# Order of the first weight parts and gathers, and the gap that loads the second expert, in a fused scan and mixture-of-experts kernel on eight cores

### Which function is being tuned?

```python
xn = _layernorm(x)
# attention part: a recurrence over the tokens
u  = xn @ Wi.T + bi ;  sp = xn @ Ws.T + bs
state = tanh(state @ A.T + u_t @ B.T) + sp_t        # token by token
attn  = (state @ C.T) @ Wo.T + bo
# ffn part: 8 experts, top 2 of each token, H = I = 1024
top_vals, top_idx = top_k(xn @ router_weight, 2); scores = softmax(top_vals)
gu = xn @ gate_up_proj[e] + bias ; gate, up = gu[..., ::2], gu[..., 1::2]
act = (clip(up) + 1) * min(gate, 7) * sigmoid(1.702 * min(gate, 7))
out = sum over e of w[t, e] * (act @ down_proj[e] + bias[e])
y = x + attn + out
```

### What was edited?

Part 1 of expert 0 is no longer loaded beside the stores of the rows but after them, part 0 is issued after the last input tile instead of the last but one, and parts 3 and 4 are issued after the first two gathers and the first loads of parts 0 and 1. In the keys, `lo` is raised from at least 1 to at least min(max(`n0`, 1), 2), so that an expert first used in pair 2 or later is loaded in gap 2 at the earliest. VectorE has one more small operation and two more waits for it.

```diff
-            g.wait_ge(s_x[15], 16)
+            g.wait_ge(s_x[16], 16)
             spec_load(0)
-            g.wait_ge(s_x[16], 16)
-            spec_load(1)
...
             g.wait_ge(s_xsB, 64)
             g.wait_ge(s_xsC, 16 * (NMC - 4))
+            spec_load(1)
             spec_load(2)
-            spec_load(3)
             g.wait_ge(s_tok, 1)
             gather(0)
             gather(1)
-            spec_load(4)
             g.wait_ge(s_lt0, 1)
             first_load(0)
             first_load(1)
+            spec_load(3)
+            spec_load(4)
             gather(2)
             gather(3)
             spec_load(5)
...
-            cE, ne, nS, lo, n0, fv = (e8[:, k, :] for k in range(6))
+            cE, ne, nS, lo, n0, fv, n2 = (e8[:, k, :] for k in range(7))
...
-                then(v.tensor_scalar(lo, lo, 1.0, None, ALU.max))
+                then(v.tensor_scalar(n2, n0, 2.0, 1.0, ALU.min, ALU.max))
                 v.tensor_scalar(mm2[:, 0, :], mm2[:, 0, :], 1000.0, None, ALU.mult)
-                v.tensor_scalar(fv, fv, -1000.0, 1000.0, ALU.mult, ALU.add)
+                then(v.tensor_scalar(fv, fv, -1000.0, 1000.0, ALU.mult, ALU.add))
+                then(v.tensor_tensor(lo, lo, n2, ALU.max))
                 then(v.tensor_tensor(n0, n0, lo, ALU.subtract))
```

### What did one profiled run look like?

One profiled execution on the slowest core, in us unless ns is written; L12 is line 12 of the kernel. 1 busy time (PEld: TensorE's weight loads), 2 busy tenths in 40 slices (PEclk: granted clock), 3 DMA queues, 4 the chain that ended last, 5 costly groups with the idle time before them and its releaser, 6 DMA issues.

```text
span 723.2 us, 12537 instructions; the slowest of 8 cores (683.2 to 723.2 us)
## 1 busy us (share of the span) xinstructions
PE 562.8 (78%) x3225; PEld 277.9 (38%) x3225; DVE 331.0 (46%) x731; ACT 217.1 (30%) x381; POOL 323.8 (45%) x328
## 2 busy tenths in 40 slices
PE   0558656797898888999899988967899899853771
PEld 0554322343444444444344444423344444321220
DVE  4934636264454354455253455451554465401342
ACT  2875401133322332334334332321223232320000
POOL 0000456353644554555454564552455554337520
PEclk9999768799999999999999999997999999995897
DMA  8998997927997959459489892997491441139998
GB/s 245 283 229 190 137 170 116 154 47 155 176 173 140 173 123 199 97 86 189 92 159 164 169 164 60 191 159 135 90 228 31 86 105 31 31 89 285 334 379 351
DMA packets 60333, 116.02 MB, mean 160 GB/s; under 512 B 32176, under 2 KB 35504, under 8 KB 54896
## 3 DMA queue, kind: packets, MB, share of 16 engines
q0 software_dynamic: 45152, 74.92, 57.5%
q1 hardware_dynamic: 14976, 40.11, 16.3%
q10 hardware_dynamic: 144, 0.19, 0.1%
HBM read 598.31 MB, written 22.81 MB: 859 GB/s over the span
## 4 chain that ended last, share of the span: by engine, by line
PE 34%; DMA 26%; issue 14%; DVE 9%; another core or an unknown queue 7%; POOL 4%; ACT 3%; SPq 2%; DVEq 1%; ACTq 0%; POOLq 0%
PE pb L591 16%; DMA wall<-W,ltI 14%; PE pb L610 13%; DMA xt<-xm 4%; DMA xn_rows<-xn 3%; POOL wall L310 3%; DMA xr<-xm 3%; PE ptr L559 2%; DVE tmp L866 2%; DMA wall<-W 2%; SPq L383 2%; PE ptr L550 1%; DVE yo L926 1%; ACT tmp L1013 1%
## 5 line engine op out<-in xcount | busy, mean ns | idle before, releaser
L310 POOL DMA_INDIRECT wall<-W,ltI x228 | 230.2, 1010 | 253.0 <-DVE tmp L872 86.7
L591 PE MATMUL pb<-wall,xT 128*128 x1248 | 299.1, 390 | 28.9 <-DMA wall<-W,ltI 19.3
L591 PEld LDWEIGHTS pb<-wall,xT 128*128 128x128 bf16 x1248 | 120.4, 100 | 165.4 <-issue 49.9
L610 PE MATMUL pb<-wall,aT 128*128 x624 | 141.9, 382 | 10.2 <-ACT out L1025 5.2
L866 DVE TENSOR_TENSOR tmp<-pb,wall 128x512 bf16<-128x512 f32 x78 | 53.5, 687 | 147.2 <-PE pb L591 123.6
L610 PEld LDWEIGHTS pb<-wall,aT 128*128 128x128 bf16 x624 | 59.7, 98 | 77.7 <-issue 14.3
L1025 ACT ACTIVATE out<-pb,tkw 128x512 bf16<-128x512 f32 x78 | 54.0, 693 | 58.1 <-PE pb L610 57.0
L1009 ACT ACTIVATE gw<-prec 128x64 bf16<-128x64 f32 x96 | 21.4, 223 | 153.5 <-PE prec L496 106.0
L1019 ACT COPY aT<-ptr 128x1024 bf16<-128x1024 bf16 x39 | 39.5, 1012 | 91.5 <-PE ptr L559 71.0
L875 DVE TENSOR_TENSOR tmp<-tmp 128x512 bf16<-128x512 bf16 x78 | 32.8, 420 | 69.7 <-ACT tmp L1013 58.9
L872 DVE TENSOR_TENSOR tmp<-pb,wall 128x512 bf16<-128x512 f32 x78 | 53.3, 684 | 20.7 <-PE pb L591 17.5
(11 more groups left out here) (167 smaller groups left out, 411.3 us busy)
## 6 DMA issues: line engine op xcount, KB each, us to landing
pair_rows<-out SPq DMA_DIRECT2D x39, 256.0 KB
xt<-xm SPq DMA_DIRECT2D x16, 512.0 KB, 15.1
xr<-xm SPq DMA_DIRECT2D x16, 512.0 KB
y<-yo SPq DMA_DIRECT2D x16, 512.0 KB, 16.5
wall<-W POOLq DMA_DIRECT2D x4, 1152.0 KB, 24.4
xn_rows<-xn SPq DMA_DIRECT2D x16, 256.0 KB, 23.0
wall<-W,ltI POOLq DMA_INDIRECT x228
wall<-W POOLq DMA_DIRECT2D x2, 1024.0 KB, 13.8
```

What stands on the lines that cost most here:

```text
L310: g.indirect_dma_start(out=dst, out_offset=None, in_=src, in_offset=bass.IndirectOffsetOnAxis(ap=idx, axis=0), bounds_check=top, oob_is_er ...
L591: ins = t.matmul(bank[:], xT[:, b % 4, dc, :], weights(b, o_w[k], dc), start=(dc == 0), stop=(dc == NDC - 1))
L610: ins = t.matmul(pb[4 + b % 2][:], aT[:, b % 2, fc, :], weights(b, o_w[4 + h], fc), start=(fc == 0), stop=(fc == NDC - 1))
```

### How fast was the old version?

| what | value |
|---|---|
| time, median of 3 runs | 724.8 us (723.01 to 740.35) |
| profiled execution: its time, and span of its slowest core | 724.82 us, 723.2 us (core 1) |
| spans of the eight cores | 704.1, 723.2, 710.0, 719.1, 709.5, 686.5, 683.2, 699.3 us |
| TensorE busy | 562.8 us (78%) |
| GpSimd's DMA queue, share of 16 engines' span | 57.5% |
| indirect weight loads (L310, `wall<-W,ltI`) | 228 issues, 1010 ns each on GpSimd |
| chain that ended last | PE 34%, DMA 26%, issue 14% |

### What happened to the run time?

Run time went up by 2.0%.

The changed kernel took 741.1 us (median; 734.76 to 819.68) against 724.84 us: a ratio of 1.0204, 95% interval 1.0117 to 1.0291. It became slower; whether by more than 2%, the interval leaves open.

What follows compares the result with a forecast made beforehand. From 70 to 200 us the DMA was taken to bound the kernel, TensorE waiting for weight parts. 11 us gained less 5 of new waits, with 1 for the clock, gave 7 us: 724.8 becomes 717.5 us, range 709 to 727.

Steps and rivals of the forecast that it cites:

- the new order of the first loads: At the start: first gate near 91 us instead of 100.22, second half's gate still at 108 to 111; gain nothing.
- a gain of 11 us in pair 1: Pair 1's waits of 6.55 and 4.62 us for expert 1's first parts both go once its load is put off.
- 1 us for the clock: Over the kernel: 1 us gained from the clock after fewer holes.
- what is lost early stays: After 200 us TensorE works nearly without a stop, so what is gained early should stay to the end.
- the hole: At the start, in the load queue: a new hole of some 3 us, second half's gate at 108 to 111 us.
- The idle DMA that was to take some of the price: From 150 to 160 us the DMA was only 0.22 busy, so it takes some of pair 2's added loads.
- The way to the other side: Put-off loads pile up on expert 2's; pairs 2 and 3 wait over 16 us together, and the time is 731 us.

Runs made afterwards that it cites:

- e4_formal_ahead: The changed kernel with parts 2's and 3's formal loads issued before expert 0's part 5 (part 2's also before part 4); 736.59 us, ratio 1.0143 against the kernel before.

### Why was the prediction wrong?

The forecast was 717.5 us; the kernel took 741.1. The prediction had put the new order of the first loads at nothing, the loads put off to gap 2 at a gain of 11 us in pair 1 and a price of 5 in pairs 2 and 3, and added 1 us for the clock. In fact each half of the change costs about 1%, as running each by itself shows: with the new order alone 735.4 us (ratio 1.011, 1.0041 to 1.0179), with the new keys alone 732.2 us (1.0093, 1.0048 to 1.0137); their product is the 1.0204 of the whole, closer than the intervals warrant. When pair 3 starts, the average core is 18.1 us late: 7.3 with the order alone, 11.7 with the keys alone.

Right were three things: the first gate product started at 91.38 us on core 1 (forecast: near 91, for 100.22), pair 1's weight waits went, and on the average core what is lost early stays (18.1 us at pair 3, 17.2 at pair 19).

**Cause 1: the new order leaves a hole in GpSimd's DMA queue, and expert 0's weights end later.** The rows were stored 6.3 us sooner, where some 5 us was forecast. But part 1 now crosses behind them, and as later parts landed 5.7 and 7.1 us apart, that gain is about spent (an estimate); what is left is the hole. Parts 3 and 4 wait behind the routing's indices, which came only 3 us sooner (forecast: by as much as the rows), two gathers and four formal loads (indirect loads that fetch nothing here but are counted): issued at 78.86 to 86.30 us, while the queue ran dry (DMA share 0.13 from 85 to 90 us, where it was 1.11), in all some 5 us without transfers. The last part landed at 113.67 us for 107.45, and pair 0's second half, which stands behind it in the queue, started at 113.66 for 108.93. The prediction saw the hole, took it for some 3 us, expected that start at 108 to 111 us and concluded that this half brings about nothing. The failing step is that the new order was put at nothing: with it alone pair 3 came 7.3 us late on average and the kernel took 1.011 times as long. In five kernels with the new order GpSimd goes on behind the last part at 115.7 to 117.5 us on average, in three with the old order at 108.7 to 111.5.

With the two formal loads that pair 0 waits for put ahead of the last part, and the old keys, pair 0 no longer waited long, but pair 1 still started at 135.4 us (average of four cores) as with the new order alone (135.8); the wait moved to the next loads of the queue. So the late end of the queue costs the time there, through whatever stands behind it. In the whole change gap 1 fetches nothing, and pair 0's formal loads are what stands behind it: put ahead, they let pair 3 start at 195.1 us for 201.6. No run closed the hole and kept the rest of the order, so that the late end comes from the hole is read from the trace.

**The gain of 11 us in pair 1 was mis-sized: it was some 5 us, and 2 in the whole change.** Both weight waits of core 1's pair 1 went, as forecast (6.55 and 4.62 us). But 4.0 us of waiting for the transposed tokens stood beneath them, 2.6 to 6.3 us on all eight cores. From the start of pair 0's second half to that of pair 2, with both waits in between, the average core took 45.8 us before, 40.8 with the keys alone and 43.8 in the changed kernel: 5.0 and 2.0 us gained. The prediction took a wait's length for its worth.

**Cause 2: eight parts in gap 2, not six, on most cores.** The prediction expected 4 to 6 us of new waits in pairs 2 and 3, from core 1's trace. Core 1 did wait 2.63 and 4.00 us in pair 2, though its pair 2 took 35.3 us for 26.1. Six other cores waited 8 to 14 us at one product there, and the average pair 2 took 40.6 us for 25.4. The keys say why: expert 2's first gap is half of one more than expert 1's first block, rounded down, which is 2 where expert 1 begins at block 4 and 3 where it begins at block 5. On the six cores expert 2's parts 0 and 1 share gap 2 with expert 1's six. With the lower bound of the first gap raised from 2 to 3, which takes those two out, core 6's wait fell from 13.86 to 4.15 us, and with the new keys alone the same edit lets pair 3 start at 185.9 us instead of 195.2 on average. The failing step is reading the price from one core, one of the two with the mild case: with six parts in gap 2 everywhere, under the keys alone, pair 2 took 31.7 us on average, a price of 6 us that uses up the gain of some 5; with eight on six cores it took 39.7.

The idle DMA that was to take some of the price (0.22 busy from 150 to 160 us) was filled on core 1 (0.93 after). But it was there on two cores only. In the kernel before, the same window of cores 4 and 6:

```profile
150.00:160.00 10.00, 9.91 (x57) 4.79 (x57) 6.92 (x17) 4.24 (x12) 5.84 (x7) 1.00 0.17 17
150.00:160.00 10.00, 10.00 (x63) 5.15 (x64) 2.96 (x6) 4.32 (x10) 6.83 (x7) 1.00 0.91 168
```

On the six cores the share was 0.77 to 0.94. And the change opened a larger idle stretch ahead of it: on core 1 0.27 from 112 to 130 us and 0.28 to 150, where expert 1's first three parts crossed before. A pair was taken to last some 22 us; pair 2 took 24.0 to 29.7 us before. Nor did the 1 us for the clock come, an estimate of the author's that no run shows: core 1's mean granted clock was 0.937 before and 0.931 after.

The way to the other side that the prediction named, put-off loads piling up on expert 2's, with waits over 16 us and 731 us, was this one: core 6 waited 13.86 and 3.61 us in pair 2. Its 731 us is near what the keys alone took; that the order would add as much again was not foreseen.

Not settled: how the slowest core's time follows from pair 3. With the new keys alone and the bound at 3, the average core's span fell to 711.2 us (717.2 without), yet the time stayed at 739.7. So the eight parts explain the average core's delay, but are not shown to set the time. Core 1, mostly among the slowest, has six parts in gap 2 with either bound; its median span was 719.1 us before, 729.2 with the keys alone and 732.0 with the bound at 3. It loses after pair 3 what it had not lost there: with the bound at 3 its pair 3 starts at 189.4 us for 190.3 before, its pair 19 at 631.0 for 621.3. No run took that stretch apart. With the formal loads ahead in the changed kernel pair 3 came 6.5 us sooner, but the ratio of 1.0143 (1.0075 to 1.021) overlaps the 1.0204 of the whole change.

### What carries over to other kernels?

Before moving a load out of a crowded stretch, ask when the queue next runs dry: here two transfers were put behind an engine's wait of 12.36 us for the routing's indices, some 5 us went by without transfers, and the last part landed 6.2 us later. Removing a wait gives back only what the next wait behind it leaves (here some 5 us of the 11 forecast), so look for the second-latest arrival before you sum. Where loads depend on data, read the price on every core, not the slowest: here two of eight had the mild case, and the trace came from one of them.

### What did the runs show of the hardware that was not expected?

In the changed kernel the signal of an indirect load that fetches nothing came in the order of its queue. Pair 0's second half waits for part 2's formal load, which stands behind part 5. On cores 0 to 7 TensorE went on from that wait at 112.35, 113.66, 112.02, 114.05, 114.12, 112.53, 114.60 and 113.81 us; GpSimd, waiting for part 5 itself, went on at 112.41, 113.67, 111.98, 114.10, 114.14, 112.53, 114.64 and 113.81 us, within 0.06 us of it. On core 1 the formal load had been issued at 91.75 and 93.05 us, 20.6 us before TensorE went on, and part 5 at 90.64. Issued ahead of parts 4 and 5 instead (e4_formal_ahead), at 88.30 and 89.59 us, it let the same product start at 100.92 us without a wait for weights, while part 4, issued behind it at 90.57, landed only at 105.48. What makes the signal wait is not shown.

In pair 0's second half VectorE and ScalarE have a stall whose cause the profile does not show. On core 1 of the changed kernel, in VectorE's timeline:

```profile
121.27 0.69 DVE L861 COPY xT<-ptr 128x1024 bf16<-128x1024 bf16 x1 [0.69 <-PE ptr L549]
125.79 0.69 DVE L872 TENSOR_TENSOR tmp<-pb,wall 128x512 bf16<-128x512 f32 x1 [3.83 <-remote]
```

ScalarE's next instruction came at 126.44 us after 6.79 us idle. VectorE copies the xT that TensorE then waits for in pair 1 only behind this work, at 134.66 us. In the kernel before, ScalarE idled 4.01 and 4.20 us in the same half, so a stall there is not new with the change; what it waited for stays open.
